# Mixture-of-experts vision block on one core: another layout of the one-hot block, and the list matmuls spread behind the gate and up chains

**Profile.** How to read it: one execution, slowest core, us unless ns; L and a number is a source line. 1 busy time by engine, 2 the same in 40 slices (tenths; PEclk the granted TensorE clock), 3 DMA queues, 4 the chain that set the end, 5 groups by cost and what they waited for, 6 DMA issues and landing times. The chain is left out here.

```text
span 684.8 us, 13531 instructions
## 1 busy us (share of the span) xinstructions
PE 632.1 (92%) x4640; PEld 549.7 (80%) x4640; DVE 424.0 (62%) x822; ACT 331.6 (48%) x843; POOL 310.0 (45%) x203
## 2 busy tenths in 40 slices
PE   4999879999999999998897999999999999999990
PEld 4888547777777767787785579999999999999990
DVE  2354457777777747777757526666666666666850
ACT  4664334444544436732221025555555555555840
POOL 3555124444433604332211135666666666666643
PEclk9999989999999999999989979999999999999995
DMA  7449100000000000060000314555555555555221
GB/s 265 127 145 314 68 0 1 2 1 0 0 0 0 0 2 1 0 150 23 19 19 20 127 34 146 158 157 156 157 155 156 156 155 154 156 156 159 31 19 15
DMA packets 47712, 58.25 MB, mean 85 GB/s; under 512 B 31311, under 2 KB 39959, under 8 KB 45631
## 3 DMA queue, kind: packets, MB, share of 16 engines
q1 hardware_dynamic: 13375, 49.82, 21.3%
q0 software_dynamic: 34304, 7.99, 8.6%
HBM read 50.48 MB, written 7.06 MB: 84 GB/s over the span
## 5 line engine op out<-in xcount | busy, mean ns | idle before, releaser
L1516 POOL DMA_INDIRECT y_out<-f_y,f_ids_out x48 | 107.2, 2233 | 87.3 <-issue 61.8
L1464 DVE TENSOR_TENSOR f_hid<-f_gate,psum 128x260 f32<-128x260 f32 x96 | 40.5, 423 | 84.2 <-ACT f_gate L1381 63.9
L343 POOL TENSOR_TENSOR b_kblk<-b_kT,s_headmask 96x1536 f32<-96x1536 f32 x15 | 41.7, 2780 | 86.9 <-ACT b_kT L516 86.9
L1504 POOL DMA_INDIRECT f_got<-table,f_ids x48 | 65.9, 1372 | 31.7 <-issue 19.3
L1310 PE MATMUL psum<-d_hi,f_hid_hi 128*87 128x192 f32 (+1 forms) x288 | 73.2, 254 | 0.0
L1310 PE MATMUL psum<-d_lo,f_hid_hi 128*87 128x192 f32 (+1 forms) x288 | 72.5, 252 | 0.0
L1310 PE MATMUL psum<-d_hi,f_hid_lo 128*87 128x192 f32 (+1 forms) x288 | 72.3, 251 | 0.0
L1381 ACT ACTIVATE f_gate<-psum 128x260 f32<-128x260 f32 x96 | 36.5, 381 | 70.8 <-PE psum L1285 70.8
L1285 PE MATMUL psum<-f_x_hi,gu_hi 128*128 128x260 f32 x192 | 63.1, 329 | 0.5 <-ACT f_gate L1381 0.5
L1285 PE MATMUL psum<-f_x_hi,gu_lo 128*128 128x260 f32 x192 | 60.4, 315 | 0.0
L1285 PE MATMUL psum<-f_x_lo,gu_hi 128*128 128x260 f32 x192 | 60.0, 313 | 0.0
(11 more groups left out here) (181 smaller groups left out, 1681.1 us busy)
## 6 DMA issues: line engine op xcount, KB each, us to landing
gu_raw<-expert_gu_in SPq DMA_DIRECT2D x16, 1536.0 KB, 7.7
d_raw<-expert_d_in SPq DMA_DIRECT2D x16, 576.0 KB, 7.1
a_raw<-patches_in SPq DMA_DIRECT2D x16, 512.0 KB, 4.0
table<-rows SPq DMA_DIRECT2D x1, 2210.0 KB
y_out<-d_base SPq DMA_DIRECT2D x20, 78.0 KB
a_tok_w<-tok_w_in SPq DMA_DIRECT2D x1, 768.0 KB, 4.6
f_got<-table,f_ids POOLq DMA_INDIRECT x48, 4.5
y_out<-f_y,f_ids_out POOLq DMA_INDIRECT x48, 6.4
```

The lines of the kernel that those rows point to most:

```text
L343: eng.tensor_tensor(kblk[par][:, m, :, 0:HH * PATCHES].rearrange("p b (h k) -> p b h k", h=HH), kT[:, m, :, 1:SEQ].unsqueeze(2).broadcast_ ...
L1464: nc.vector.tensor_tensor(hid[f % 2][:, :], gate[f % 2][:, :], up_b[f % 2][:, 0:CAP], ALU.mult).then_inc(s("hid_ready"), 1)
L1504: nc.gpsimd.indirect_dma_start(out=got[p][0:n, b, :], out_offset=None, in_=table, in_offset=bass.IndirectOffsetOnAxis(ap=ids[p][0:n, b:b + ...
L1516: nc.gpsimd.indirect_dma_start(out=out, out_offset=bass.IndirectOffsetOnAxis(ap=ids_out[p][0:n, b:b + 1], axis=0), in_=y[p][0:n, b, :], in ...
```

**Timings so far.**

- time, median of 3 runs: 686.13 us (684.13 to 688.13)
- profiled execution: time, span: 686.64 us, 684.8 us
- TensorE matmul busy: 632.1 us, 92%
- VectorE / ScalarE / GpSimd busy: 424.0 / 331.6 / 310.0 us
- chain that ended last, gate and up matmuls: 18% of the span
- chain that ended last, down matmuls: 10%
- chain that ended last, list matmuls: 7%
- list: weight loads, x320: 51.1 us busy, mean 249 ns
- building the one-hot block on VectorE, x16: median 1056 ns each
- low part of the hidden units on VectorE (`split_hidden`): mean 429 ns each
- conversion of the token ids on VectorE: mean 147 ns each

**Reference program.**

```python
scores = sigmoid(x @ gate_weight.T)
topk_score, topk_ids = top_k(scores.T, capacity)      # capacity 260
xg = x[topk_ids]
gate = silu(einsum('ecd,efd->ecf', xg, Wg))           # f = 768
up = einsum('ecd,efd->ecf', xg, Wu)
out = einsum('ecf,edf->ecd', gate * up, Wd) * topk_score[..., None]
y = zeros((n, d)).at[topk_ids.reshape(-1)].add(out.reshape(-1, d))
```

**Modification.** The one-hot block is stored with the slots innermost, `[TT, TILES, SLOTP]` instead of `[TT, SLOTP, TILES]`, so the 87 columns that one list matmul loads are neighbours instead of 20 elements apart. The constant `iota` shrinks to one row of 87 values that is broadcast over the tiles. The twenty list matmuls of an expert are no longer one block behind the first up chain: two stand behind each of the first ten gate and up chains. The conversion of the ids on VectorE moves from the second block to the sixth (`FET - 1`).

```diff
-        hot = [sb(f"hot{p}", [TT, SLOTP, TILES], FP16) for p in range(2)]
+        hot = [sb(f"hot{p}", [TT, TILES, SLOTP], FP16) for p in range(2)]
...
+        PARTS = [range(i, i + 2) for i in range(0, TILES, 2)]
...
-            def list_tokens(e, p):
-
-                pe.wait_ge(s("hot_ready"), e + 1)
-                pe.wait_ge(s("slotid_ready"), e + 1)
-                if not least(e, 1):
-                    pe.wait_ge(s("ids_ready"), e)
-                for i in range(TILES):
-                    last = nc.tensor.matmul(ids_b, hot[p][:, :, i], slotid[p][:, i, :], start=(i == 0),
+            def list_tokens(e, p, tiles):
+
+                if tiles[0] == 0:
+                    pe.wait_ge(s("hot_ready"), e + 1)
+                    pe.wait_ge(s("slotid_ready"), e + 1)
+                    if not least(e, 1):
+                        pe.wait_ge(s("ids_ready"), e)
+                for i in tiles:
+                    last = nc.tensor.matmul(ids_b, hot[p][:, i, :], slotid[p][:, i, :], start=(i == 0),
                                             stop=(i == TILES - 1), skip_group_check=True)
-                last.then_inc(s("listed"), 1)
+                if tiles[-1] == TILES - 1:
+                    last.then_inc(s("listed"), 1)
...
+                n_part = 0
                 for f in range(FET):
...
                         last.then_inc(s("gate_done" if g == 0 else "up_done"), 1)
 
-                    if two and f == 0:
-                        list_tokens(e + 2, p)
+                        if two and n_part < len(PARTS):
+                            list_tokens(e + 2, p, PARTS[n_part])
+                            n_part += 1
...
-                list_tokens(q, q)
+                list_tokens(q, q, range(TILES))
...
-                nc.vector.tensor_tensor(hot[p][:, :, :], t["iota"], col.unsqueeze(1).broadcast_to([TT, SLOTP, TILES]),
+                nc.vector.tensor_tensor(hot[p][:, :, :], t["iota"].unsqueeze(1).broadcast_to([TT, TILES, SLOTP]),
+                                        col.unsqueeze(2).broadcast_to([TT, TILES, SLOTP]),
                                         ALU.is_equal).then_inc(s("hot_ready"), 1)
...
-                    if f == 1 and after >= 2:
+                    if f == FET - 1 and after >= 2:
                         token_ids(e + 2, p)
...
-        "iota": np.tile(np.arange(SLOTP, dtype=np.float16)[:, None], (TT, 1, TILES)),
+        "iota": np.tile(np.arange(SLOTP, dtype=np.float16), (TT, 1)),
```

**Effect.** The edit saved 3.5% of the run time.

The kernel with the change took 663.26 us (median of 4 runs, 661.47 to 664.12) against 687.13 us for the kernel before, measured beside it (684.13 to 690.43). The ratio is 0.9648, with a 95% interval of 0.9597 to 0.9699: 24 us faster. The forecast was 657 us with a range of 646 to 675.

A forecast was written before the change was run, and what follows sets the result against it. TensorE was taken as the bound of the expert stage. Per expert 4.4 - 1.4 - 1.15 = 1.85 us, times 14 is 26 us, plus 3 us for two opening lists: 686 - 29 is about 657 us, range 646 to 675.

The forecast's parts named there:

- the block (3.0): Expert stage, TensorE: the block of twenty list matmuls goes, 3.01 us per expert removed.
- the clock (1.4): The 15 chain matmuls behind the list block: 3.18 us at clock 0.50 instead of 1.8, 1.4 us lost per expert.
- The pairs (1.4): List matmuls spread behind the chains: twenty loads and short matmuls at about 0.07 us each add 1.4 us per expert.
- the wait (1.15): Transposes on TensorE, idle until VectorE has converted the token ids: about 1.15 us added per expert.
- The price was the stride: List matmul loads: 0.07 us contiguous against 0.15 us now; if the load itself is the price, 702 us (slower 0.04).
- The clock would recover: TensorE: spread in pairs, the list makes no low-clock stretch, 1.4 us per expert; if the clock alone falls, 677 us.
- A new wait of 1.15 us for the conversion of the ids: Transposes share a PSUM bank with the ids; VectorE converts last: 0.35 us subtraction and 0.15 us conversion more, 1.15 us idle.
- Neither the later gather nor VectorE's own work looks binding: Expert stage: the later gather and VectorE's own work set no limit; no time was added for them.
- The two lists at the opening would give 3 us: Start of the expert stage: the two lists built there give 3 us more, once.

**Why the prediction was right, and where its steps were not.**

The main cause of the gain is what the twenty list matmuls of an expert cost TensorE. Before, the block took 3.01 us, and the granted clock fell to 0.50 behind it, the 1.2 GHz level, which made the next 15 chain matmuls 1.5 us longer. After, the same matmuls add 1.55 us in pairs, the clock stays at 1.00, and the transposes come 1.39 us later. 3.01 + 1.5 - 1.55 - 1.39 = 1.57 us per expert; measured were 17.05 - 15.51 = 1.54 us, 20.0 us over 13 expert periods out of 24 us.

The forecast had 1.85 us per expert. Its terms for the block (3.0) and the clock (1.4) were near; the forecast took 14 steps between chain matmuls at the low clock for 15, so the clock's share is 1.5. The pairs (1.4) and the wait (1.15) were 0.15 and 0.24 us too low.

The price was the stride: right. The forecast took a contiguous load at 0.07 us per matmul from the transposes, against 0.15 us strided. In one block, contiguous loads took 0.83 us for twenty, 0.04 us each; in pairs behind chains 0.078 us each. Of a pair's 0.155 us, 0.085 us lie in the step behind the first matmul of the chain that follows (0.205 instead of 0.12 us), which a block pays once and ten pairs ten times. With the old layout the spread pairs cost 0.30 us each pair, 3.0 us per expert as the block did, and the kernel took 685.4 us, not faster than before (ratio 0.9989, 0.9953 to 1.0025).

The clock would recover: right, but not only by spreading. With the layout alone, the list still one block of now 0.83 us, the windows show 1.00 throughout in an undisturbed expert, which takes 13.45 us. In that kernel the clock falls in every third expert for another reason: TensorE stands idle for 6 to 7 us, and it is at 0.50 when TensorE goes on.

A new wait of 1.15 us for the conversion of the ids: right in mechanism, and a little small. It is 0.98 to 1.58 us of idle time in the trace, 1.2 in the mean, and 1.39 us between starts. But it wasn't a price that could be had back by moving the conversion. With the conversion one block earlier the wait was gone and the kernel took 669.4 us, 6 us more than with the wait.

"Neither the later gather nor VectorE's own work looks binding": this step failed. GpSimd's gathers of token rows are stretched by VectorE's comparison that builds the one-hot block (the one-hot operation) and by the work behind it. Two changes came together. The ids are now converted late, so the third gather of an expert is issued beside the one-hot operation, and no longer ahead of it. With the spreading and the late conversion alone, in the old layout, it took 3.02 us instead of 1.43, and the time by which GpSimd's six issues of an expert are longer than alone, their stretching, rose from 0.15 to 2.1 us. And in the new layout the one-hot operation went from 1.06 to 1.96 us, which makes it 3.1 us. Storing its other operand in full changed nothing (1.96 us). What both new forms of it share is that the operand of the tokens' slots is broadcast along the innermost axis; the order of the output is new in both too, and no run parts the two. The Trainium skill, "VectorE: DVE Perf Modes", section "What auto-detection actually checks", states that a two-source operation gets its double rate only if every tensor is 16-bit with step 1 or -1. The trace agrees: the old form had that step in both operands, and 1740 elements took 1.06 us; with a step of 0 in the slots' operand they took 1.96.

GpSimd's issue of an indirect DMA doesn't get on while VectorE is in an operation with both inputs in SBUF that began before it. At the opening of the stage two gathers took 2.14 and 2.64 us; with the one-hot operations moved away from them they took 1.46 and 1.28 us. VectorE's fp32 subtractions that make the low parts of the weights (`d_lo`, `gu_lo`) and of the hidden units (`f_hid_lo`) act in the same way; for them this is read from timelines, as no run took them away. In the kernel after, 29 of the 96 issues are over 0.1 us longer than the others of their kind, and all 29 start while VectorE is in one of these four operations; each is longer by what that operation, or the row of them behind it, still had to run, less 0.12 us. Issues that start beside an operation that reads PSUM are not longer. So the third gather grew from 1.43 to 3.93 us, since the one-hot operation, two `d_lo` and one `gu_lo` follow each other without a gap until 2.6 us behind its start; with the short old operation a gap of 0.36 us comes ahead of `gu_lo`, and the gather runs from there. With another 0.5 us on the gather ahead, beside `gu_lo`, GpSimd's six issues came to 15.5 us with their gaps of 0.3 us, the same as TensorE's period. The Trainium skill, "SBUF — State Buffer", section "Who interferes with whom", states that a tensor_tensor with both inputs in SBUF contends with GpSimd's reads, and infers that the writing of DMA descriptors isn't held up by one. Here the issues are held up, by 0.7 to 1.4 us at the opening and by 2.5 us in each expert, and the measurement decides.

That the one-hot operation sets a limit behind TensorE's was shown by taking 19 of its 20 tiles away. The layout alone, which leaves TensorE 13.45 us per expert, took 675.7 us (16.44 us per expert) with it and 649.6 us without most of it; the kernel with the conversion one block earlier took 669.4 and 649.9 us. Without most of the stretching it no longer matters whether the list is spread. So of the 3.6 us per expert that the layout gives TensorE, 3.0 are lost, and 1.9 of these come back when the one-hot operation is cut; the transposes then wait for gathers that land late. That the 1.4 us wait of the whole change hides under the same limit is not shown: that kernel was not run without the one-hot operation. Nor does GpSimd's full row in it prove a limit there, since the length of an issue takes up slack: a gather issued 0.04 us behind the start of a one-hot operation of 1.96 us (in a kernel of the layout alone) ended 5.35 us behind it, and one issued 1.55 us behind it (in the whole change) 5.48 us. That the failed step left the forecast inside its range is luck: the terms for TensorE alone gave 15.2 us per expert, and GpSimd's row, by itself unforeseen, was no longer than TensorE's with the wait.

The two lists at the opening would give 3 us: failed. The two lists were done 1.8 and 4.8 us sooner after the stage began, but the first transposes then waited 6.9 us for their gathers and started 15.04 us into the stage instead of 14.75. The gathers' landing sets that start, and two of them had been stretched. Without this term the forecast's sum is 26 us; the stage gave 20.7. The other 3.3 us of the profiled difference lie in unchanged stages ahead of the experts, 0.8 us of them before the smaller constant is loaded, and 1.2 to 1.3 us where the clock was at 0.50 in the profiled execution of the kernel before. The same dip is in the trace of the kernel with another order at the opening, whose instructions are those of the kernel after up to there, so it is not the change's doing. Single times of the kernel before range over 6 us.

What stays open: why the whole change, with its wait, is faster than the layout alone (663.3 against 675.7 us). With the layout alone the adds landed as late as 13.0 us after their issue against 8.1 us at most in the whole change, and ScalarE stood for them, and TensorE behind it; that the wait keeps the adds clear of the weight loads was not tried.

**What to carry to other kernels.**

A stationary operand that is used once for three columns cost here little but its load, 0.15 us from columns 40 bytes apart and 0.04 us from neighbouring ones: store it so that its columns are neighbours, and ask what the other layout does to the operation that writes it. When the bound engine is given 3.6 us back, add up the period of each other engine with its gaps first; here GpSimd, which had needed 12.5 us and stood idle for 4.3, was held up by operations of VectorE that were themselves off the path. A wait that the trace names as the last one is worth removing only if nothing else stalls once it is gone: here its removal cost 6 us. And before a transfer is issued later, look at what the other engines do at that moment.

**What the runs showed of the hardware.**

- A load of 104 x 87 fp16 from neighbouring columns: mostly 117 to 128 ns as recorded, and 0.042 us per load and matmul in a block; with 40 bytes between columns 228 to 257 ns and 0.15 us.
- The granted clock stayed at 1.00 through a list block of 0.83 us and fell to 0.50 at about the end of one of 3.01 us. It stayed at 1.00 through the 0.98 to 1.58 us in which TensorE waited in each expert, and was at 0.50 behind an idle stretch of 6.58 us.
- The same fp16 comparison of 1740 elements per partition took 1.06 us with step 1 innermost in both operands and 1.96 us with step 0 innermost in one of them.
- An indirect gather's issue on GpSimd took 1.28 us alone and 2.64 us with 1.48 us of it beside the one-hot operation; it took 0.86 us for 8 rows and 1.43 us for 86.
- An issue that started inside a VectorE tensor_tensor with both inputs in SBUF, fp16 or fp32, ended later by what that operation, or the gapless row behind it, still had to run, less 0.12 us (3.93 us beside a row that ended 2.62 us behind its start). One that started first kept its time: a gather 0.38 us ahead of a `gu_lo` of 0.95 us took 1.31 us.
